# Count matrix of a graph network: the loop over 98 strips written out in the program of three engines

## The diff under test

VectorE, PE and ScalarE no longer loop over the strips two at a time. The 98 strips stand one behind the other in the program of each of the three, the strip's number is a constant of the program, and table entries are read 14 at a time, seven times in all. The inner loop over a strip's groups stays a loop. SyncE and GpSimd keep their loops over pairs of strips.

```diff
+ATONCE = 14
...
+def every_window(m, eng, wins, body):
+
+
+    lo, end = Held(m, eng, "lo", NG - 1), Held(m, eng, "end", NG)
+    for first in range(0, NWIN, ATONCE):
+        for j, entry in enumerate(window_entries(m.nc, eng, wins, first, ATONCE)):
+            lo.set(entry & 255)
+            end.set(entry >> 8)
+            body(first + j, (first + j) % 2, lo.value, end.value)
...
-            windows(m, dve, d["wins"], body)
+            every_window(m, dve, d["wins"], body)
...
-            windows(m, pe, d["wins"], body)
+            every_window(m, pe, d["wins"], body)
...
-            with act.Fori(0, NWIN, 2) as w0:
-                entries = window_entries(nc, act, d["wins"], bounded(nc, act.snap(w0), NWIN - 2), 2)
-                for u, entry in enumerate(entries):
+            for first in range(0, NWIN, ATONCE):
+                for j, entry in enumerate(window_entries(nc, act, d["wins"], first, ATONCE)):
                     more.greatest((entry >> 8) - (entry & 255), 1)
                     visits.add(more.value)
-                    evacuate(bounded(nc, act.snap(w0 + u), NWIN - 1), u)
+                    evacuate(first + j, (first + j) % 2)
```

## What the kernel has to compute

```python
edge_index = jnp.stack([src, dst])                       # dst is sorted
x = _layernorm(x + _L0_gnn_ref(x, edge_index, ...))      # SAGE, two convolutions
x = _layernorm(x + _L1_gnn_ref(x, W, att, edge_index))   # attention, top 8 of each row
x = _layernorm(x + _L2_gnn_ref(x, edge_attr_128, src, dst, ...))  # GRU, two steps
x = _layernorm(x + _L3_gnn_ref(x, W, b, src, dst))       # two hops

# in the layers, over and over:
s   = jax.ops.segment_sum(x[src], dst, num_segments=N)   # = A^T-style product with a count matrix
deg = jax.ops.segment_sum(ones, dst, num_segments=N)
a_e = jax.ops.segment_sum(edge_attr, dst, num_segments=N)  # the sums of edge attributes
```

## Where the time went without the edit

| | before |
|---|---|
| median of 3 runs | 2666.78 us (2664.93 to 2668.53) |
| profiled execution, its time | 2666.3 us |
| its span | 2664.4 us |
| busy, PE / DVE / ACT / POOL | 2091.0 / 1748.7 / 829.5 / 842.0 us |
| instruction queues q8, q14 | 21 packets of 0.34 MB, 17 packets of 0.14 MB |
| one-hot of the sources' blocks, L342 on DVE | 586 times, 482 ns each, from 42.3 to 573.4 us |
| one-hot of the low parts, L341 on DVE | 586 times, 252 ns each |
| edge attribute transfers on SP's queue | 293 times, 128 KB each, 2.1 us to landing |

### Its profile

The page is one execution under the profiler, slowest core; times in us unless marked ns, Lnnn a source line. Parts: engine busy times, 40 slices in busy tenths (PEclk is TensorE's granted clock), DMA queues, the critical chain, the costliest instruction groups (busy, mean ns, idle before and its releaser), DMA issues. The chain is left out here.

```text
span 2664.4 us, 39514 instructions
## 1 busy us (share of the span) xinstructions
PE 2091.0 (78%) x8265; PEld 833.0 (31%) x8266; DVE 1748.7 (66%) x3558; ACT 829.5 (31%) x1572; POOL 842.0 (32%) x944
## 2 busy tenths in 40 slices
PE   4988887747887986787787777777873797998998
PEld 1333333323443651121121111111211354544454
DVE  4877777746786556998898898988984242332112
ACT  0123334431010114555555555555551121221000
POOL 1001111110000003777777777777777000000000
PEclk9999999988898995555555555556555898998999
DMA  1222222214112220111111111111111333221110
GB/s 41 81 77 77 74 77 73 73 35 133 55 57 82 64 54 12 16 20 17 19 17 20 20 16 20 18 18 20 17 19 19 113 107 89 58 71 56 57 32 24
DMA packets 204782, 129.58 MB, mean 49 GB/s; under 512 B 34200, under 2 KB 203898, under 8 KB 204744
## 3 DMA queue, kind: packets, MB, share of 16 engines
q1 hardware_dynamic: 176008, 114.32, 14.6%
q0 software_dynamic: 28736, 14.77, 4.0%
HBM read 95.68 MB, written 33.32 MB: 48 GB/s over the span
## 5 line engine op out<-in xcount | busy, mean ns | idle before, releaser
L1374 POOL DMA_INDIRECT g_parts<-heads,at_rowno x800 | 767.8, 960 | 284.6 <-issue 255.7
L817 PE MATMUL g_agg<-g_AT,g_parts 128*128 (+1 forms) x2625 | 525.7, 361 | 45.3 <-PEq L882 36.1
L1421 PE MATMUL at_s_ps<-at_none,at_identb 128*128 128x448 bf16 x700 | 372.0, 531 | 239.4 <-ACT g_parts L1460 138.7
L1422 PE MATMUL at_s_ps<-at_ajp,at_pick 12*128 12x448 bf16 x700 | 369.7, 528 | 0.0
L817 PEld LDWEIGHTS g_agg<-g_AT,g_parts 128*128 128x128 bf16 x2625 | 259.8, 100 | 302.0 <-PEq L882 37.9
L367 PE MATMUL bd_cnt_ps<-bd_hot_hd,bd_hot_lo 128*128 128x512 bf16 x586 | 226.1, 390 | 97.8 <-DVE bd_hot_hd L342 79.7
L342 DVE TENSOR_SCALAR bd_hot_hd<-bd_codes,bd_shifts,gi_places 128x800 bf16<-128x800 int16 x586 | 282.4, 482 | 0.0
L341 DVE TENSOR_SCALAR bd_hot_lo<-bd_low,gi_lows 128x128 bf16<-128x128 int16 x586 | 147.9, 252 | 143.7 <-issue 104.4
L1460 ACT COPY at_S<-at_s_ps 128x448 f32<-128x448 f32 x350 | 181.8, 533 | 164.0 <-PE at_s_ps L1422 112.4
L1421 PEld LDWEIGHTS at_s_ps<-at_none,at_identb 128*128 128x128 bf16 x700 | 73.4, 105 | 487.0 <-ACT g_parts L1460 238.3
L1460 ACT COPY g_parts<-at_s_ps 128x448 f32<-128x448 f32 x350 | 181.0, 531 | 129.7 <-PE at_s_ps L1422 122.2
(11 more groups left out here) (345 smaller groups left out, 2183.0 us busy)
## 6 DMA issues: line engine op xcount, KB each, us to landing
bd_ring<-in_edge_attr SPq DMA_DIRECT2D x293, 128.0 KB, 2.1
g_parts<-heads,at_rowno POOLq DMA_INDIRECT x800, 2.4
g_parts<-ptab SPq DMA_DIRECT2D x12, 672.0 KB, 5.8
ptab<-g_stage SPq DMA_DIRECT2D x14, 336.0 KB, 2.9
c_inv<-inv SPq DMA_DIRECT2D x14, 224.0 KB, 2.6
c_xT<-xT SPq DMA_DIRECT2D x14, 224.0 KB, 2.7
g_meT<-meT SPq DMA_DIRECT2D x14, 224.0 KB, 2.5
g_ind<-ind SPq DMA_DIRECT2D x14, 224.0 KB, 2.6
```

The lines of the kernel that those rows point to most:

```text
L817: ins = nc.tensor.matmul(out, d["parts"][:, k, part, :], d["AT"][:, k, bass.ds(c * CH, CH)], start=(k == 0 and part == 0), stop=(k == KB - ...
L1374: nc.gpsimd.indirect_dma_start(G[:, k, :], None, heads, bass.IndirectOffsetOnAxis(ap=rowno[:, k:k + 1], axis=0)).then_inc(q[f"gath{half}"] ...
L1421: nc.tensor.matmul(s_ps[n % SIDES][:, 0:CH], identb[:], none[:, cols], start=True, stop=False)
L1422: nc.tensor.matmul(s_ps[n % SIDES][:, 0:CH], pick[:, h, :], ajp[:, cols], start=False, stop=True).then_inc(q["smm"], 1)
```

## Timing with the edit

The edit hardly moved the run time (-0.4%).

| | before | after |
|---|---|---|
| median of 6 runs | 2665.65 us | 2656.04 us |
| ratio, 95% interval | | 0.996, 0.995 to 0.997 |
| span of the profiled execution | 2664.4 us | 2654.6 us |
| first and last edge transfer issued by SyncE | 38.34, 560.26 us | 38.22, 561.48 us |
| end of PE's last matmul of the stage | 574.96 us | 565.92 us |

The kernel is 9.6 us faster, 0.4%. The stage that was changed ends 9.0 us earlier in the profiled executions, and what follows it took the same time within 0.8 us.

The account below looks back on a forecast made before the run. SyncE's own pace was taken to end the stage near 564.5 us instead of 574.96, a gain of about 10 us, with what follows moving up whole: 2657 us, range 2651 to 2670.

Parts of the forecast that it names:

- The turns: VectorE between strip pairs: 1.59 us idle against 0.34 at an ordinary visit; removing 42 of 49 turns saves 52 us.
- What the two engines could do alone: VectorE and PE, if nothing else held them: the stage of 531 us shrinks to about 480 to 490 us.
- The saving held back by SyncE: In the stage, 40 us of further saving on VectorE and PE goes into PE's wait for SyncE.
- The term left unsized: Table reads in the stage: whatever seven reads of 14 entries cost more than reads of two, subtracted from 52 us.
- SyncE's pace as the limit: SyncE's edge transfers: 522 us first to last, only 1.5 us waiting for PE; its own pace then ends the stage.
- The end of the stage: SyncE's last issue at 559 to 560 us, PE ending near 564.5 instead of 574.96: about 10 us gained.
- What follows moves up whole: After the stage: a chain behind barriers, which starts earlier by the stage's gain and keeps its length.
- ScalarE has slack: In the stage, ScalarE (like GpSimd) has slack; no size was given.
- The way to the other side: Fetching the written-out program stops VectorE every strip: stage about 594 us, kernel about 2729 us; chance of slower 0.15.

## Afterwards

### Why the prediction was right, and the term that was off

The main cause of the outcome: writing out the loops frees VectorE and PE of their turns, worth 42.8 us where nothing else holds them (2622.67 us without the edge transfers, 2665.42 before), but only 9.6 us of that reach the time, because SyncE, whose program was left as it was, issues one edge transfer for each visit at a pace of its own and now ends the stage. Slowing SyncE alone by 0.145 us a visit, 42.5 us over its 293 visits, made the changed kernel 39.8 us longer (2695.85 us), and leaving its transfers out made it 33.4 us shorter (2622.67 us).

- *The turns.* The prediction put 1.59 us on a turn of the loop and 0.34 on an ordinary boundary. After the change the ordinary boundary costs 0.24 us, and VectorE's idle time put down to its own issue fell from 104.4 to 33.3 us. The wait was rightly named. Its size came from one turn: the 48 turns inside the stage took 72.2 us by the timeline of VectorE before, 1.50 us each, from 1.42 to 1.66.
- *What the two engines could do alone.* Predicted 480 to 490 us for the stage; with SyncE's transfers left out it took 490 us, the upper end. The saving held back by SyncE was called 40 us and was 33.4. The term left unsized was the price of reading 14 entries at once: one read takes a median of 1570 ns and up to 3226, against 532 for a read of two in the kernel before, and VectorE stood 1.82 to 3.73 us at each of the six reads inside the stage, 17.0 us together, where six turns of 1.50 us had been 9.0. The turns' 72.2 us less 17.0 for the reads and an estimated 42 x 0.24 = 10 for ordinary boundaries leave 45 us, near the 42.7 by which the stage shrank without the transfers.
- *SyncE's pace as the limit.* Predicted from the fact that SyncE took 522 us from its first to its last transfer and waited for PE only 1.5 us. It took 523.3 us after the change, with no wait for PE, and PE's sums of edge attributes waited 29.3 us for SyncE. With SyncE written out alone, in the kernel before, the time stayed at 2666.19 us against 2666.93, so it was no limit before. Right.
- *The end of the stage.* Predicted last issue 559 to 560 us and PE's end at 564.5; measured 561.48 and 565.92. Both came about 1.4 us later, so the stage ended 9.0 us earlier and not 10. That 2657 us was predicted and 2656.04 measured, 1 us apart, is in part luck: the median of before, from which the prediction subtracted, was 2666.78 us over three executions and 2665.65 over six.
- *What follows moves up whole.* 2089.4 us before and 2088.7 after. Right.
- *ScalarE has slack.* Its 49 table loads vanished, 61.6 us less busy time. Put back in the changed kernel they cost nothing: 2655.79 us.
- *The way to the other side*, that fetching the longer program stops VectorE at every strip, did not come. The stage's share of the instruction queues grew from 0.01 MB to 0.44 MB, and after the first visit and outside the six reads no idle time of VectorE in the stage was above 1.02 us. The Trainium skill, "Runtime: NRT & Kernel Launch", section "Instruction fetch mechanics", says that a sequencer streams a long program while it runs it, and that a taken branch whose target lies outside the pages it holds stalls until that page is fetched. By that rule straight code need not stop at each strip, and the trace agrees: with the strips one behind the other a boundary cost 0.24 us.

The turns of both VectorE and PE had to go for the whole gain. With VectorE's loop alone written out the kernel took 2661.03 us, 5.9 us under that of before. In its profiled execution, one of the slower ones (2665.14 us), PE's own turn came forward, 50.9 us of idle time with up to 1.4 us at a time, and the stage ended only 0.5 us earlier; where the 5.9 us of the median came from is not shown.

### What to carry to other kernels

When engines walk the same sequence of visits through a ring, list for each its own time from first to last visit and how long it waited: an engine that took 522 of 531 us and waited 1.5 us is the next limit, and caps the gain near the difference (here 9 us, and 9.6 were measured), however large the saving on the others. Before taking overhead from two engines in lockstep, look whether the third has it too; here the third engine's turns were worth another 16 us once the others' had gone, and nothing by themselves. A filling ring of buffers gives an engine's free pace within a strip for nothing, by the spacing of its first transfers, but not what its turns add: SyncE's 1.56 us a visit would be 456 us from the first transfer to the last, and it took 523. Across a turn its spacing was 2.5 to 2.8 us.

### What the runs showed of the hardware

A read of table entries into registers is not a fixed cost: two entries took 532 ns on VectorE and 14 took 1570 ns by the median, (1570 - 532) / 12 = 87 ns for each further entry, and the longest took 3226 ns. VectorE's stops at the six reads inside the stage were 3.68, 1.82, 3.73, 2.24, 3.68 and 1.83 us; what makes some twice as long was not tried.

The longer of these stops also reach TensorE's clock. The timeline of PE in the changed kernel behind the stop of 3.73 us:

```profile
339.63 0.61 PE L379 MATMUL bd_cnt_ps<-bd_hot_hd,bd_hot_lo 128*128 128x512 bf16 x1 [3.76 <-DVE bd_hot_hd L354]
...
342.64 0.38 PE L379 MATMUL bd_cnt_ps<-bd_hot_hd,bd_hot_lo 128*128 128x512 bf16 x1
```

Behind 3.76 us of idle time the matmul took 0.61 us, and at 342.64 us it took 0.38 again. The granted clock of the stretch from 300 to 350 us reads 0.97 as a mean, so part of it was at the lower of the clock's two levels (1.2 GHz and not 2.4); in the kernel before it was 1.00 there. Not every stop did this. In stretches of 10 to 15 us about the six reads the granted clock was 0.77, 0.83, 0.83 and 0.68 at VectorE's stops of 3.68, 3.73, 2.24 and 3.68 us, and 1.00 at those of 1.82 and 1.83.

Two more semaphore increments in SyncE's loop of 293 visits cost 0.145 us a visit by the spacing of its transfers, 72 ns each, though the trace gives an increment on that engine 17 ns: here the recorded duration is a quarter of what the instruction took from the engine's pace.
